# Attention scores in two products: the causal mask's product behind both instead of between them

## The chip, the cores and the metric

The kernel runs on one core of one Trainium2 chip. The metric is the device time of one execution in microseconds, taken as the median of several runs. The engines' names in the profile are PE (TensorE's matmuls), PEld (TensorE's weight loads), DVE (VectorE), ACT (ScalarE), POOL (GpSimd) and SP (SyncE). L1161 is line 1161 of the kernel.

## The reference

The program is a chain of twelve residual stages over x of 1,024 tokens by 256 features, four kinds of layer, each a feed-forward stage, a mixing stage and the feed-forward stage again. Three of the twelve stages hold causal attention over the 1,024 tokens: the mixing stage of the first layer (16 heads, strictly causal, four windowed 8-wide features to a 32-wide query) and the attention ahead of both feed-forward stages of the third layer (32 heads of 64, 8 key heads). In the form that matters here:

```python
scores = jnp.einsum('bqhd,bkhd->bhqk', q, k) / np.float32(np.sqrt(HEAD_DIM))
causal = jnp.tril(jnp.ones((S, S), bool))
scores = jnp.where(causal[None, None], scores, jnp.float32(-1e+30))
attn = jax.nn.softmax(scores, -1)
o = jnp.einsum('bhqk,bkhd->bqhd', attn, v)
```

## The kernel before

All three attention stages use one class, `GroupAttention`. A group is one key head with its four query heads. Its work is cut into 32 units (`UNITS = 4 * NT`): eight tiles of 128 queries, in the order `ORDER = (4, 3, 5, 2, 6, 1, 7, 0)`, times four heads. The first attention stage has 4 groups and the other two have 8 each, so there are 20 groups and 640 units.

A unit takes one tile of 128 queries against all keys up to its own tile: 128 to 1,024 keys, in one or two blocks of up to 512 columns, and each block is one bank of `psS`. Values are held in fp32r. A float32 value is split in a first and a second part. The query operand holds both parts on its 128 partitions; `keys[0]` holds the keys' first part and `keys[1]` their second. So the scores of a block are the sum of two products in PSUM with the same stationary operand `queries` (128 by 128) and `w` moving columns, w being 256, 384 or 512. The last block of a unit, and it alone, contains the diagonal 128 by 128 square. On that square a third product is added, an identity matrix in bf16 times a mask in bf16 (0 where allowed, -1e30 where not). Before the change this third product stands between the two others (L1158, L1161, L1162). Each matmul has a weight load of its own in the trace, also where the same queries are loaded twice.

The engines work through steps written out by hand, each engine through its own queue in order:

- PE, step s: `scores` of unit s+8 (waits until the exponential of the unit two before has emptied the half of `psS`), then `turn` of unit s+4 (transposes of the probabilities, fp32, 128 columns each, L1174, waits for `scaled`), then a third of the `values` of an earlier quad (L1194), then a job of the hooks in the second and third stretch (projection L1507 or output product L1643).
- DVE: the row maximum of a unit's scores from PSUM (L1271, waits for `scored`), the reciprocal of the row sum (L1283), the second part of the transposed probabilities (L1298).
- ACT: the exponential out of PSUM with the row sum (L1224, waits for the maximum), the first part of the transposed probabilities (L1240).
- POOL: the probabilities times the reciprocal (L1257).

The semaphore `scored` is raised by the last matmul of a unit's scores. `psS` holds two units at a time.

Of the kernel before, what the change touches and what calls it, by code (L numbers as in the profile page):

```python
# [21 lines left out]
P = 128  # L22
# [109 lines left out]
class Norm:  # L132
# [99 lines left out]
    def pe(self, pe, bank):  # L232
        for half in range(NH):
            for t in range(half * 4, half * 4 + 4):
                if t % 2:
                    pe.wait_ge(self.odd_rows, t // 2 + 1)
                else:
                    pe.wait_ge(self.even_rows, t // 2 + 1)
                for k in range(KD):
                    last = self.nc.tensor.transpose(bank(half, k)[:, (t % 4) * P:(t % 4 + 1) * P],  # L240
                                                    self.rows[:, t, k * P:(k + 1) * P], self.core.ident[:])
            last.then_inc(self.turned, 1)
# [168 lines left out]
def norm_ffn(core, weights, chunks, gates_per_pair, routing=None, kind="plain", norm_weight=None):  # L411

    nc, s = core.nc, Stage(core)
    x, ident = core.x, core.ident
    quant = gates_per_pair == 0
# [399 lines left out]
def l1_scan(core):  # L825

    nc, s = core.nc, Stage(core)
    x, xnT, ident = core.x, core.xnT, core.ident
    N = 16
# [177 lines left out]
class GroupAttention:  # L1011
# [131 lines left out]
    def pe(self, pe, groups):  # L1143
        nc = self.nc

        def scores(g, n, last):
            if not self.exists(n, last):
                return
            self.hooks.before_scores(pe, g, n)
            if n >= 2:  # L1150
                pe.wait_ge(self.exped, self.UNITS * g + n - 1)
            qt, head = self.tile(n), n % 4
            which = (self.parity + n // self.UNITS) % 2
            queries, keys = self.q[which][:, head, qt * P:(qt + 1) * P], self.k[which]
            for b in range(qt // 4 + 1):
                out = self.psS[:, n % 2, b, :]
                w = min(max((qt + 1) * P - b * HALF, 2 * P), HALF)
                nc.tensor.matmul(out[:, 0:w], queries, keys[0][:, b * HALF:b * HALF + w], start=True, stop=False)  # L1158
                if b == qt // 4:
                    diagonal = out[:, qt % 4 * P:(qt % 4 + 1) * P]  # L1160
                    nc.tensor.matmul(diagonal, self.ident16[:], self.mask16[:], start=False, stop=False)  # L1161
                done = nc.tensor.matmul(out[:, 0:w], queries, keys[1][:, b * HALF:b * HALF + w],  # L1162
                                        start=False, stop=True)
            done.then_inc(self.scored, 1)

        def turn(g, n, last):
            if not self.exists(n, last):
                return
            pe.wait_ge(self.scaled, self.UNITS * g + n + 1)
            for j, c in enumerate(self.chunks(n)):  # L1170
                self.hooks.before_turn(pe, g, c)
                self.wait_empty(pe, g, c, last)
                for b in range(4 * j, min(self.blocks(n), 4 * j + 4)):
                    done = nc.tensor.transpose(self.psT[:, self.bank(c), (b % 4) * P:(b % 4 + 1) * P],  # L1174
                                               self.p[:, n % 4, b * P:(b + 1) * P], self.ident[:])
                done.then_inc(self.filled[self.bank(c)], 1)

        def values(g, s, last):

            quad, r = s // 4, s % 4  # L1180
            if s < 0 or r == 3:
                return
            blocks = self.blocks(s)
            lo, hi = r * blocks // 3, (r + 1) * blocks // 3
            if lo == 0 and hi > 0:
                latest = {self.bank(c): c for n in range(4 * quad, 4 * quad + 4) for c in self.chunks(n)}
                for bank, c in latest.items():
                    pe.wait_ge(self.emptied[bank], self.before(g, c, last) + 1)
                pe.wait_ge(self.kept, NT * g + quad + 1)
            for i in range(lo, hi):  # L1190
                b = blocks - 1 - i
                self.hooks.before_values(pe, g, quad, b)
                for m in range(2):
                    done = nc.tensor.matmul(  # L1194
                        self.psO[:], self.v[:, b, :],
                        self.pT[m][:, self.place(quad) + b, :, :].rearrange("p h w -> p (h w)"),
                        start=i == 0 and m == 0, stop=i == blocks - 1 and m == 1)
            if r == 2:
                done.then_inc(self.valued, 1)

        def start():
            scores(0, 0, False)
            scores(0, 1, False)

        def step(g, s, last):
            scores(g, s + 8, last)
            turn(g, s + 4, last)
            values(g, s, last)
            self.hooks.pe_step(pe, g, s, last)
        self.run(pe, groups, start, step)  # L1210
# [120 lines left out]
class Splits(Hooks):  # L1331

    PIECES = ((None, 1), (None, 0), (0, 1), (1, 1), (0, 0), (1, 0))
    ROUND_AT = {6: (0,), 8: (1,), 10: (2,), 12: (3,), 15: (4,), 18: (5,)}
    SPLIT_AT = {7: 0, 11: 2, 14: 3, 17: 4, 20: 5}
# [97 lines left out]


class L2Hooks(Splits):

# [411 lines left out]
def l0_attention(core):  # L1863

    nc, s = core.nc, Stage(core)  # L1870
    x, xnT, ident = core.x, core.xnT, core.ident
    G, NB, W, H = 4, 8, 4, 16
# [228 lines left out]
def l2_delta_inputs(core, d):  # L2101

    nc, s = core.nc, Stage(core)
    xnT, ident = core.xnT, core.ident
    H, DK, CT = d.H, d.DK, d.CT
# [211 lines left out]


def l2_delta_chunks(core, d):

    nc, s = core.nc, Stage(core)  # L2330
# [466 lines left out]
def l2_delta(core):  # L2797
    d = Delta(core)
    l2_delta_inputs(core, d)
    l2_delta_chunks(core, d)  # L2800
    d.memory.close()


def program(nc, dram, stages=STAGES):
    core = Core(nc, dram)
    with ExitStack() as stack:
# [17 lines left out]
        for stage in stages:  # L2824
            if stage == "l0f":
                norm_ffn(core, "l0_ffn", 6, 0)
            if stage == "l1f":
                norm_ffn(core, "l1_ffn", 20, 2, ("l1_router", 16, 4, 0.8, 4, 0.2))
            if stage == "l3f":
                norm_ffn(core, "l3_ffn", 16, 1, ("l3_router", 8, 2, 1.0, 0, 0.0))  # L2830
            if stage == "l0a":
                layernorm(core)
                l0_attention(core)
            if stage == "l1a":
                layernorm(core)
                l1_scan(core)
            if stage == "l2f":
                l2_attention(core)
                norm_ffn(core, "l2_ffn", 32, 1, ("l2_router", 16, 4, 1.0, 0, 0.0), "rms", "l2_ff_ln_w")
            if stage == "l2a":  # L2840
                layernorm(core)
                l2_delta(core)
            if stage == "l3a":
                layernorm(core)
                l3_attention(core)
# [114 lines left out]
```

## Time and profile before

| what | value |
|---|---|
| median of 3 runs | 3817.97 us (3817.18 to 3822.41) |
| the profiled execution's own time | 3819.36 us |
| its span | 3817.3 us |
| PE busy | 3310.2 us (87%) |
| DVE busy | 2474.8 us (65%) |
| ACT busy | 1965.0 us (51%) |
| POOL busy | 1693.1 us (44%) |
| granted clock of TensorE, mean | 0.948 |

Terms of a sum come from the profiled execution and are laid against its 3819.36 us; the median of the runs is 1.4 us below that. Busy time of PE and PEld overlap, since weights are loaded while an earlier matmul streams. Starts of matmuls are recorded and their ends are modelled, so the distance from one start to the next is the safer reading, and a recorded start can be earlier than the time at which the columns really begin to stream.

### The profile page before, as it was taken

How to read it: one execution, taken by the hardware profiler on the slowest of the kernel's cores; microseconds unless marked ns; L12 is line 12 of the kernel's file. 1: busy time of each engine (PE TensorE's matmuls, PEld its weight loads, DVE VectorE, ACT ScalarE, POOL GpSimd, SP SyncE). 2: the span in 40 equal slices, each digit the busy share in tenths (PEclk: the TensorE clock that was granted, in tenths of full speed). 3: DMA queues.
4: the chain of work that ended last, by engine and by line, in shares of the span. 5: the costliest groups of instructions: out<-in, count | busy, mean ns of one | idle time of the engine just before them, and what ended most of it. 6: DMA issues, size and time to landing. Idle time of an engine off the chain costs nothing. (4 is left out here: it accounts for less than half of the span.)

```text
span 3817.3 us, 55139 instructions
## 1 busy us (share of the span) xinstructions
PE 3310.2 (87%) x16736; PEld 2550.3 (67%) x16736; DVE 2474.8 (65%) x4877; ACT 1965.0 (51%) x3957; POOL 1693.1 (44%) x1293
## 2 busy tenths in 40 slices
PE   5798698479898989988995999789889987998979
PEld 4566576148566666666883899666666666886767
DVE  4687554865487878875557565477778875555554
ACT  3787433334376767764333333266667774334333
POOL 1666211742366666752212555376666662221111
PEclk8899899899899999999998999799999998999989
DMA  2000231333101111103320000110111102332232
GB/s 75 22 31 2 73 109 58 132 102 118 57 25 28 30 28 27 27 4 116 110 83 26 1 1 1 40 27 25 25 28 30 30 9 90 112 108 83 73 95 75
DMA packets 81186, 204.05 MB, mean 53 GB/s; under 512 B 17179, under 2 KB 20379, under 8 KB 80662
## 3 DMA queue, kind: packets, MB, share of 16 engines
q1 hardware_dynamic: 80774, 200.74, 16.9%
q8 instruction: 129, 2.11, 0.2%
q14 instruction: 139, 1.14, 0.1%
q10 hardware_dynamic: 144, 0.07, 0.0%
HBM read 170.86 MB, written 4.69 MB: 46 GB/s over the span
## 5 line engine op out<-in xcount | busy, mean ns | idle before, releaser
L1257 POOL TENSOR_TENSOR probs<-probs,row_inverse 128x640 f32<-128x640 f32 (+7 forms) x640 | 737.6, 1158 | 539.3 <-DVE row_inverse L1283 528.9
L549 PE MATMUL psUp<-xnT_part,weights_part 128*128 128x512 f32 x3456 | 832.6, 390 | 3.7 <-DVE hidden L702 2.5
L549 PEld LDWEIGHTS psUp<-xnT_part,weights_part 128*128 128x128 f32 x3456 | 649.8, 188 | 141.1 <-issue 3.2
L526 POOL TENSOR_TENSOR weights_part<-weights,weights_part 128x768 fp32r<-128x768 f32 x136 | 251.0, 1849 | 1006.6 <-ACT weights_part L605 1006.6
L1271 DVE TENSOR_REDUCE neg_max<-psS 128x1 f32<-128x640 f32 (+7 forms) x640 | 477.1, 746 | 146.6 <-PE psS L1162 145.0
L1298 DVE TENSOR_TENSOR probsT_part<-psT,probsT_part 128x512 fp32r<-128x512 f32 (+1 forms) x960 | 502.9, 551 | 92.0 <-ACT probsT_part L1240 80.6
L1240 ACT ACTIVATE probsT_part<-psT 128x512 fp32r<-128x512 f32 (+1 forms) x960 | 436.4, 491 | 215.9 <-PE psT L1174 212.6
L1224 ACT ACTIVATE probs<-psS,neg_max 128x640 f32<-128x640 f32 (+7 forms) x640 | 475.5, 743 | 102.7 <-DVE neg_max L1271 84.0
L1158 PE MATMUL psS<-k_part,q_parts 128*128 128x512 f32 (+1 forms) x960 | 414.7, 432 | 113.3 <-ACT probs L1224 74.5
L1174 PE MATMUL psT<-ident,probs 128*128 128x128 f32 x2880 | 444.8, 279 | 39.0 <-POOL probs L1257 30.4
L559 PE MATMUL psDown<-hidden_part,weights_part 128*128 128x512 f32 x1728 | 448.9, 397 | 32.2 <-DVE hidden_part L722 32.2
L1194 PE MATMUL psO<-probsT_part,v_parts 128*128 128x512 f32 x1440 | 443.0, 423 | 26.1 <-DVE probsT_part L1298 22.9
L623 ACT ACTIVATE hidden_part<-hidden 128x512 fp32r<-128x512 f32 x296 | 187.1, 632 | 454.5 <-DVE hidden L717 424.9
L707 DVE TENSOR_TENSOR prod<-psUp,silu 128x512 f32<-128x512 f32 x272 | 188.1, 692 | 341.2 <-ACT silu L616 341.2
L559 PEld LDWEIGHTS psDown<-hidden_part,weights_part 128*128 128x128 f32 x1728 | 330.1, 192 | 107.6 <-issue 23.3
L1174 PEld LDWEIGHTS psT<-ident,probs 128*128 128x128 f32 x2880 | 346.6, 142 | 76.4 <-issue 28.6
L1162 PE MATMUL psS<-k_part,q_parts 128*128 128x512 f32 (+1 forms) x960 | 396.0, 413 | 0.0
L722 DVE TENSOR_TENSOR hidden_part<-hidden,hidden_part 128x512 fp32r<-128x512 f32 x296 | 205.3, 694 | 209.3 <-ACT hidden_part L623 209.3
L1158 PEld LDWEIGHTS psS<-k_part,q_parts 128*128 128x128 f32 x960 | 186.3, 194 | 192.9 <-ACT probs L1224 80.2
L616 ACT ACTIVATE silu<-psUp 128x512 f32<-128x512 f32 x272 | 162.4, 597 | 265.7 <-PE psUp L549 265.1
L1194 PEld LDWEIGHTS psO<-probsT_part,v_parts 128*128 128x128 f32 x1440 | 243.1, 192 | 71.7 <-issue 29.8
L717 DVE TENSOR_TENSOR hidden<-prod,gates 128x512 f32<-128x512 f32 x272 | 200.3, 736 | 16.6 <-DVE prod L707 4.9
(315 smaller groups left out, 4841.0 us busy)
## 6 DMA issues: line engine op xcount, KB each, us to landing
gates<-gate_rows SPq DMA_DIRECT2D x136, 512.0 KB, 4.0
weights<-in_l_ffn SPq DMA_DIRECT2D x148, 384.0 KB, 4.4
qk_swapped<-qk_raw SPq DMA_DIRECT2D x384, 64.0 KB, 2.0
bc_broadcast<-bc_rows SPq DMA_DIRECT2D x32, 512.0 KB, 4.4
w_group<-in_l_wgroup SPq DMA_DIRECT2D x16, 384.0 KB, 3.2
q_whole<-q_steps SPq DMA_DIRECT2D x32, 128.0 KB
w_o_group<-in_l_wo SPq DMA_DIRECT2D x16, 256.0 KB, 3.2
rope<-in_l_rope SPq DMA_DIRECT2D x2, 1024.0 KB, 5.4
```

The lines of the kernel that those rows point to most:

```text
L526: nc.gpsimd.tensor_tensor(w[1][:, j, :], wt[:, j, :], w[0][:, j, :].bitcast(F32), ALU.subtract).then_inc(w_split, 1)
L549: last = nc.tensor.matmul(psU[:, u % 2, g, :], wp[:, j, g * D + k * P:g * D + (k + 1) * P], xp[:, k, cols(half)], start=n == 0, stop=n == ...
L559: last = nc.tensor.matmul(psD[:, 2 * half + k, :], wp[:, j, 2 * D + k * P:2 * D + (k + 1) * P], hp[:, u % 2, :], start=opening and n == 0, ...
L1158: nc.tensor.matmul(out[:, 0:w], queries, keys[0][:, b * HALF:b * HALF + w], start=True, stop=False)
L1162: done = nc.tensor.matmul(out[:, 0:w], queries, keys[1][:, b * HALF:b * HALF + w], start=False, stop=True)
L1174: done = nc.tensor.transpose(self.psT[:, self.bank(c), (b % 4) * P:(b % 4 + 1) * P], self.p[:, n % 4, b * P:(b + 1) * P], self.ident[:])
L1194: done = nc.tensor.matmul(self.psO[:], self.v[:, b, :], self.pT[m][:, self.place(quad) + b, :, :].rearrange("p h w -> p (h w)"), start=i = ...
L1224: nc.scalar.activation(self.p[:, n % 4, 0:w], scores[:, 0:w], ACT.Exp, bias=self.negmax[:, at:at + 1], accum_out=self.rowsum[:, at:at + 1] ...
L1240: nc.scalar.activation(out, in_, ACT.Copy).then_inc(self.first[self.bank(c)], 1)
L1257: self.nc.gpsimd.tensor_tensor(self.p[:, n % 4, 0:w], self.p[:, n % 4, 0:w], self.rinv[:, at:at + 1].to_broadcast([P, w]), ALU.mult).then_ ...
L1271: nc.vector.tensor_reduce(self.negmax[:, at:at + 1], scores[:, 0:self.blocks(n) * P], AX.X, ALU.max, negate=True).then_inc(self.maxed, 1)
L1298: nc.vector.tensor_tensor(out, in_, first.bitcast(F32), ALU.subtract).then_inc(self.emptied[self.bank(c)], 1)
```

## The change

In the last block of each unit, the product of the mask moves from between the two products of the queries to behind both. The second product of such a block no longer ends the accumulation, the mask's product does, and it also raises `scored`. Number, operands and sizes of the matmuls are as before. The other hunks of the diff only take out blank lines.

```diff
@@ -1155,12 +1145,13 @@
             for b in range(qt // 4 + 1):
                 out = self.psS[:, n % 2, b, :]
                 w = min(max((qt + 1) * P - b * HALF, 2 * P), HALF)
+                diagonal = b == qt // 4
                 nc.tensor.matmul(out[:, 0:w], queries, keys[0][:, b * HALF:b * HALF + w], start=True, stop=False)
-                if b == qt // 4:
-                    diagonal = out[:, qt % 4 * P:(qt % 4 + 1) * P]
-                    nc.tensor.matmul(diagonal, self.ident16[:], self.mask16[:], start=False, stop=False)
                 done = nc.tensor.matmul(out[:, 0:w], queries, keys[1][:, b * HALF:b * HALF + w],
-                                        start=False, stop=True)
+                                        start=False, stop=not diagonal)
+                if diagonal:
+                    done = nc.tensor.matmul(out[:, qt % 4 * P:(qt % 4 + 1) * P], self.ident16[:], self.mask16[:],
+                                            start=False, stop=True)
             done.then_inc(self.scored, 1)
```

## Rows read from the trace of the kernel before

**Rows 1.** Stretches: length; busy us of PE, PEld, DVE, ACT, POOL; clock, DMA, GB/s.

```profile
108.50:385.50 277.00, 243.70 (x1376) 183.93 (x1374) 216.83 (x521) 216.03 (x499) 186.00 (x152) 0.97 0.05 17
1046.00:1720.60 674.60, 606.77 (x3170) 444.61 (x3168) 528.23 (x1187) 465.25 (x1072) 433.74 (x375) 0.98 0.10 24
2490.00:3161.00 671.00, 605.43 (x3146) 442.06 (x3147) 522.93 (x1173) 461.89 (x1065) 438.92 (x378) 0.98 0.10 24
```

**Rows 2.** TensorE's waits in the second stretch (us, times, longest).

```profile
PE psS L1158 <- ACT probs L1224: 23.1, 34, 1.2
PE psT L1174 <- POOL probs L1257: 13.9, 8, 2.0
PE psT L1643 <- DVE oT L1601: 10.6, 8, 1.5
```

**Rows 3.** The same in the first stretch.

```profile
PE psS L1158 <- ACT probs L1224: 19.7, 35, 1.3
```

**Rows 4.** Line 1271: what it waited for (us, times), then who waited for it.

```profile
  PE psS L1162: 145.0, 170
...
  ACT probs L1224: 84.0, 132
```

**Rows 5.** Matmuls by line and shape (count, busy us, mean ns).

```profile
L1162 PE MATMUL psS<-k_part,q_parts 128*128 128x512 f32 x480 | 208.0, 433 | 0.0
...
L1161 PE MATMUL psS<-mask_bf,ident_bf 128*128 128x128 bf16 x640 | 149.6, 234 | 0.0
...
L1162 PE MATMUL psS<-k_part,q_parts 128*128 128x256 f32 x320 | 120.9, 378 | 0.0
```

**Rows 6.** Weight loads by line (count, busy us, mean ns).

```profile
L1174 PEld LDWEIGHTS psT<-ident,probs 128*128 128x128 f32 x2880 | 346.6, 142 | 76.4 <-issue 28.6 <-DVE probsT_part L1298 22.4 <-POOL probs L1257 8.2
...
L1162 PEld LDWEIGHTS psS<-k_part,q_parts 128*128 128x128 f32 x960 | 195.3, 203 | 19.2 <-issue 10.8
L1158 PEld LDWEIGHTS psS<-k_part,q_parts 128*128 128x128 f32 x960 | 186.3, 194 | 192.9 <-ACT probs L1224 80.2 <-issue 72.8 <-POOL q_parts L1586 9.0
...
L1161 PEld LDWEIGHTS psS<-mask_bf,ident_bf 128*128 128x128 bf16 x640 | 62.6, 98 | 128.0 <-issue 116.8
```

**Rows 7.** Timeline of matmuls in one 1,024-key unit (start us, length us).

```profile
1615.55 0.40 PE L1162 MATMUL psS<-k_part,q_parts 128*128 128x512 f32 x1
1615.78 0.40 PE L1158 MATMUL psS<-k_part,q_parts 128*128 128x512 f32 x1
1616.02 0.23 PE L1161 MATMUL psS<-mask_bf,ident_bf 128*128 128x128 bf16 x1
1616.06 0.48 PE L1162 MATMUL psS<-k_part,q_parts 128*128 128x512 f32 x1
1616.38 0.38 PE L1174 MATMUL psT<-ident,probs 128*128 128x128 f32 x2
```

**Rows 8.** Timeline of the weight loads of that unit.

```profile
1615.20 0.19 PEld L1158 LDWEIGHTS psS<-k_part,q_parts 128*128 128x128 f32 x1 [0.44 <-ACT probs L1224]
1615.31 0.19 PEld L1162 LDWEIGHTS psS<-k_part,q_parts 128*128 128x128 f32 x1
...
1616.02 0.10 PEld L1161 LDWEIGHTS psS<-mask_bf,ident_bf 128*128 128x128 bf16 x1 [0.28 <-issue]
1616.02 0.20 PEld L1162 LDWEIGHTS psS<-k_part,q_parts 128*128 128x128 f32 x1
1616.17 0.35 PEld L1174 LDWEIGHTS psT<-ident,probs 128*128 128x128 f32 x2
```

**Rows 9.** Timeline of matmuls in one unit of 256 columns.

```profile
1183.51 0.28 PE L1158 MATMUL psS<-k_part,q_parts 128*128 128x256 f32 x1
1183.64 0.23 PE L1161 MATMUL psS<-mask_bf,ident_bf 128*128 128x128 bf16 x1
1183.68 0.36 PE L1162 MATMUL psS<-k_part,q_parts 128*128 128x256 f32 x1
1183.88 1.16 PE L1174 MATMUL psT<-ident,probs 128*128 128x128 f32 x7
```

## The prediction

> **What bounds the kernel now.** Only the three attention stretches hold the lines of the change, so the first view is the table of busy time by stretch [rows 1]. They are 277, 675 and 671 us long, 1,623 us in all, and hold 640 units; a unit is 2.2 us in the first and 2.6 us in the others. In each of them PE is busy for 88 to 90% of the time, DVE for 78%, ACT for 69 to 78%, POOL for 64 to 67%, and the granted clock is 0.97 to 0.98. PE comes first, but "busy" counts modelled ends, so the second view is the list of PE's waits. In the second stretch PE waited 23.1 us for exponentials, 13.9 us for POOL's scaled probabilities and 10.6 us for the output rows, some 48 us of 675, 7% [rows 2]; in the first it waited 19.7 us of 277 for exponentials, 7% [rows 3]. The rest of the time PE had something to do. So PE's order of work mostly sets the pace, and in some steps it is the loop from the scores through the maximum and the exponential back to the emptied half of `psS`: the maximum waited 170 times in 640 for the scores, and the exponential 132 times for the maximum [rows 4].
>
> The third view is the timeline of one unit, matmuls and weight loads, since the change moves one short matmul among longer ones. The reader is to look at starts. From one product of 512 columns to the next of the same kind it takes 0.23 us [rows 7]. Around the mask it goes: first product to mask 0.24, mask to second product 0.04, second product to the first transpose 0.32, together 0.60 us [rows 7]. Two products without the mask would be 0.46, so the mask costs 0.14 us, though its 128 columns are a quarter of what streams in 0.23, some 0.06. The rest is the load behind it. The second product's queries are loaded only once the mask's matmul has started (1616.02) [rows 8]; this load is 203 ns long on the mean [rows 6], and 0.06 us of streaming cannot cover it. The row of the second product says the same: it lasts 0.48 us where an undisturbed one lasts 0.40, so its columns begin 0.08 us after its recorded start, that is 0.12 us after the mask's start [rows 7]. With 256 columns it goes 0.13, 0.04, 0.20, together 0.37 us, and the queries' product again streams some 0.11 to 0.12 us after the mask's start [rows 9].
>
> **The change part by part.** Nothing is removed or added; per unit three matmuls and three loads change places. No wait and no DMA is added, and the only thing passed is a part of PE's own queue.
>
> First part, the second product right behind the first. Its queries are now loaded while the first product streams. With 512 columns that is the pair already in the trace, 0.23 us [rows 7]. With 256 columns the trace has no such pair. The bounds: two loads of queries start 0.11 us apart (1615.20, 1615.31) [rows 8], which is less than the 0.13 us that the first product of 256 columns takes, so it costs nothing; above, a load seen whole, 0.19 us, would make it 0.06 us longer. I take nothing, since it is the distance of loads and not their length that keeps up elsewhere.
>
> Second part, the mask behind the second product: 0.24 us after it with 512 columns, 0.13 with 256, as behind the first [rows 7, 9]. The identity's load, 98 ns on the mean, starts with the mask's matmul in both places [rows 6, 8].
>
> Third part, what stands behind the mask now. That is the load for the first transpose of the turned unit in nearly all of the 640 units. A load for a transpose is 142 ns on the mean against 203 ns for the queries behind the mask and 194 ns for the first product's [rows 6]. So it ends 0.06 us sooner, and where the queries' columns start 0.12 us after the mask, the transpose starts after 0.06 to 0.07, which is what the mask's own streaming takes. The bounds are 0.07 (fully hidden) and 0.12 (as exposed as the queries' load); I take 0.07, by the row that is about this very kind of load. The Trainium skill, "TensorE: Matmul & The Clock Gate", section "LDWEIGHTS (loading the stationary operand)", prices a load by its columns alone, P / 1.2 ns, whatever the operand; by that the transposes' load is as long as the queries', and this part gains nothing. The rows of this trace, 142 against 203 and 194 ns, speak against it.
>
> The sum of a unit, from the first product of its last block to the first transpose: with 512 columns 0.23 + 0.24 + 0.07 = 0.54 against 0.60 us; with 256 columns 0.13 + 0.13 + 0.07 = 0.33 against 0.37 us. That is 0.05 us of PE's time a unit. `scored` moves too: with 512 columns it came at 0.24 + 0.04 + 0.48 = 0.76 us after the first product's start, and now at 0.23 + 0.24 + 0.23 = 0.70; with 256 columns 0.13 + 0.04 + 0.36 = 0.53, now 0.13 + 0.13 + 0.23 = 0.49 [rows 5, 7, 9]. So the maximum can start 0.04 to 0.06 us sooner, and both outputs of PE move forward by about the same.
>
> Over some 600 units (640 without those whose transpose waits for POOL or stands elsewhere) 0.05 us makes 30 us of PE's time. How much of it reaches the end? All of it, if everything in the loop hangs on PE. Less, since 7% of PE's time is waits [rows 2, 3], and DVE at 78% and ACT at up to 78% [rows 1] work in a fixed order and have less slack with each us that PE gives back: where the next wait is for an exponential that stood in ACT's queue behind something else, nothing is gained. Bounds 0.4 and 1.0; I take 0.7, which is 21 us. 3819.4 - 21 = 3798.4 for a profiled run, and the median of the runs lies 1.4 us below: 3797. What is late next is then the exponential for `psS` (L1224) and POOL's scaling (L1257), whose waits in PE should grow.
>
> **The rivals.**
>
> The transposes' load is as exposed as the queries' load was. The loss only moves from one load to the next: 0.23 + 0.24 + 0.12 = 0.59 against 0.60 us, nothing for PE. What remains is `scored`, 0.06 us sooner, which counts where the maximum had waited for it and PE then for the exponential. PE waited so 34 times in the second stretch and 35 in the first [rows 2, 3], about 104 in all three: 104 x 0.06 = 6 us at most, half of it likely. That gives 3815, from 3811 to 3818. For it speaks that no row shows a transpose's load behind a bf16 matmul; against it the 142 ns. The price by columns of the Trainium skill ("TensorE: Matmul & The Clock Gate", "LDWEIGHTS (loading the stationary operand)") leads to this rival's time.
>
> Slower: the first load for a transpose behind the bf16 mask starts only when the mask's matmul is through. It is one mechanism at one place. The identity's load shows something like it: it isn't pulled ahead under the first product, but starts 0.24 us after it, with the mask's matmul itself [rows 7, 8]. If the transposes' load waited for the mask's whole 234 ns [rows 5], the transpose would start 0.23 + 0.06 = 0.29 us after the mask; a unit would take 0.23 + 0.24 + 0.29 = 0.76 against 0.60 us, or 0.55 against 0.37, some 0.17 more: 600 x 0.17 x 0.7 = 71 us, from 3818 to 3889. It decides from a distance of 0.12 us on. If it waited only for the end of the streaming, the transpose would come at about 0.12, which is the first rival. Against it: the queries' load starts in the same 0.01 us as the mask's matmul [rows 8].
>
> The saving is eaten by the clock. A granted clock of 0.98 is 4% of the time at 1.2 GHz, some 27 us of the second stretch, 71 us over all three with the first's 0.97 [rows 1]. If PE's longer waits made that share half as large again, 35 us more at half speed would cost some 18 us: 3815. To be slower than before it would have to double. Against it: the longest of the listed waits are 1 to 2 us, and they grow only by what was saved.
>
> **How the numbers follow.** Chances: 0.66 for the forecast, 0.20 for the first rival, 0.07 for the slower one, 0.07 for the clock or another order of ACT and DVE that eats the saving. The forecast's own range is 0.4 x 30 to 1.0 x 30 us, 3788 to 3807. The range for 8 in 10 takes in the first rival and the larger saving of steps in which the sooner `scored` counts too: 3786 to 3817. A measurement of this kernel tells about 0.2%, 7.6 us, from no change. Faster by more than that: nearly all of the forecast, 0.65, and a quarter of the first rival, 0.05, so 0.70. Within it: 0.21. Slower: 0.09.
>
> **What would show it.** In the trace of the changed kernel, the second product of 256 columns 0.12 to 0.13 us behind the first, and of an undisturbed length, about 0.28 us; the load of the second product 188 to 194 ns, not 203; the mask's matmul followed by a transpose with 0.07 us between the starts (0.12 would be the first rival, near 0.3 the slower one); the maximum's wait shifted to the mask's matmul, and shorter in the sum than 145 us; a PE whose busy time falls by some 30 us and whose waits for exponentials and POOL grow by some 10. The prediction is wrong if the distance behind the mask is 0.12 us or more, if the product of 256 columns waits for its load, or if PE's waits take up the whole saving.

## The result, and the profile after

The changed kernel takes 3799.82 us (median of 5 runs, 3796.29 to 3803.08) against 3817.97 us before (median of 5, 3812.18 to 3822.41). The ratio is 0.9952, 95% interval 0.994 to 0.9964: 18 us faster, where 21 were forecast. A second measurement of the same kernel beside three experiments gave 3799.36 us, ratio 0.9955 (0.994 to 0.997).

The page's first part, for the whole span of 3801.2 us (busy us, share of the span, instructions):

```profile
PE 3279.7 (86%) x16736; PEld 2543.0 (67%) x16736; DVE 2472.7 (65%) x4877; ACT 1959.5 (52%) x3957; POOL 1691.5 (44%) x1293
```

PE's busy time fell from 3310.2 to 3279.7 us with the same 16,736 matmuls. The other rows are within 8 us of what they were.

The three attention stretches, with the columns of [rows 1]:

```profile
108.00:382.50 274.50, 238.38 (x1375) 182.15 (x1373) 216.68 (x521) 214.84 (x499) 185.40 (x152) 0.98 0.05 17
1047.00:1714.00 667.00, 592.16 (x3168) 439.87 (x3166) 527.04 (x1187) 462.25 (x1072) 433.14 (x375) 0.99 0.10 24
2484.00:3148.00 664.00, 592.95 (x3153) 439.13 (x3153) 523.25 (x1179) 462.17 (x1069) 439.48 (x379) 0.98 0.10 24
```

They are 275, 667 and 664 us long against 277, 675 and 671: 17.1 us less in all. These borders are read by eye. From the first product of scores to the last product of values of each stretch, by recorded starts, the three make 1632.2 us against 1651.4, 19.2 us less, with PE busy for 1442.0 us against 1476.3, 34.3 less; the rest of the span is 3.0 us longer in this execution and 1.1 us shorter in that of the second measurement. So the gain lies in the attention stretches. The granted clock is 0.98 to 0.99 in them, where it was 0.97 to 0.98.

The timeline of a unit of 1,024 keys (start us, length us), which answers to [rows 7]:

```profile
1611.26 0.40 PE L1149 MATMUL psS<-k_part,q_parts 128*128 128x512 f32 x1
1611.49 0.40 PE L1150 MATMUL psS<-k_part,q_parts 128*128 128x512 f32 x1
1611.73 0.23 PE L1153 MATMUL psS<-mask_bf,ident_bf 128*128 128x128 bf16 x1
1611.80 0.39 PE L1165 MATMUL psT<-ident,probs 128*128 128x128 f32 x2
```

From the first product (1611.26) to the second 0.23, to the mask 0.24, to the first transpose 0.07: 0.54 us, where it was 0.60. Over the units of 1,024 keys the medians of these distances are 229, 230 and 67 ns (the middle one is 228 to 239 from unit to unit, 238 in the median when the units of 512 keys are counted in). From the first product to the second transpose, the reading that also holds what is left of the wait for weights, the median fell from 699 to 645 ns. The second product lasts 0.40 us and no longer 0.48: its columns begin at its recorded start.

The weight loads of the same unit answer to [rows 8]:

```profile
1611.26 0.19 PEld L1150 LDWEIGHTS psS<-k_part,q_parts 128*128 128x128 f32 x1
1611.72 0.10 PEld L1153 LDWEIGHTS psS<-mask_bf,ident_bf 128*128 128x128 bf16 x1 [0.28 <-issue]
1611.74 0.20 PEld L1165 LDWEIGHTS psT<-ident,probs 128*128 128x128 f32 x2
```

The second product's queries are loaded while the first one streams (with a start of 1611.26, the first product's own). The identity's load still starts only with the mask's matmul, and the transposes' loads start right behind it.

A unit of 256 columns, against [rows 9]:

```profile
1608.85 0.28 PE L1149 MATMUL psS<-k_part,q_parts 128*128 128x256 f32 x1
1608.97 0.28 PE L1150 MATMUL psS<-k_part,q_parts 128*128 128x256 f32 x1
1609.09 0.23 PE L1153 MATMUL psS<-mask_bf,ident_bf 128*128 128x128 bf16 x1
1609.15 0.61 PE L1165 MATMUL psT<-ident,probs 128*128 128x128 f32 x4
```

0.12, 0.12 and 0.06 us, together 0.30, where it was 0.37. To the second transpose the median, over units whose block of 256 columns is their second, fell from 472 to 420 ns, and with 384 columns from 586 to 538.

By line and shape, matmuls and then weight loads (count, busy us, mean ns), against [rows 5] and [rows 6]:

```profile
L1150 PE MATMUL psS<-k_part,q_parts 128*128 128x512 f32 x480 | 192.4, 401 | 0.0
...
L1153 PE MATMUL psS<-mask_bf,ident_bf 128*128 128x128 bf16 x640 | 148.8, 233 | 0.0
...
L1150 PE MATMUL psS<-k_part,q_parts 128*128 128x256 f32 x320 | 91.5, 286 | 0.0
```

```profile
L1165 PEld LDWEIGHTS psT<-ident,probs 128*128 128x128 f32 x2880 | 312.7, 142 | 69.4 <-issue 28.6 <-DVE probsT_part L1289 26.2 <-POOL probs L1248 9.8
...
L1150 PEld LDWEIGHTS psS<-k_part,q_parts 128*128 128x128 f32 x960 | 185.2, 193 | 51.9 <-issue 22.0
...
L1153 PEld LDWEIGHTS psS<-mask_bf,ident_bf 128*128 128x128 bf16 x640 | 62.2, 97 | 83.9 <-issue 69.0
```

The second product is 32 ns shorter with 512 columns (401 against 433) and 92 ns shorter with 256 (286 against 378; the modelled length held the wait for its weights). The queries' load is 193 ns on the mean, no longer 203, and the transposes' is 142 as before, also behind the mask.

PE's waits over the whole kernel (us, times, longest), before and then after:

```profile
PE psS L1158 <- ACT probs L1224: 74.5, 105, 4.6
...
PE psT L1174 <- POOL probs L1257: 30.4, 18, 2.1
...
PE psO L1194 <- DVE probsT_part L1298: 22.9, 29, 2.1
...
PE psT L1174 <- DVE probsT_part L1298: 7.1, 25, 0.5
```

```profile
PE psS L1149 <- ACT probs L1215: 77.3, 106, 4.1
...
PE psT L1165 <- POOL probs L1248: 32.8, 18, 2.3
...
PE psO L1185 <- DVE probsT_part L1289: 27.3, 34, 2.1
...
PE psT L1165 <- DVE probsT_part L1289: 10.3, 35, 0.5
```

The four together grew from 134.9 to 147.7 us, by 12.8. The row maximum's waits, against [rows 4]:

```profile
  PE psS L1153: 136.9, 169
```

The maximum waited 136.9 us for the scores, which now end with the mask, and 145.0 before. Where it waits for them, it starts 0.06 us sooner after the unit's first product than before: the medians are 0.97 us against 1.03 with a last block of 256 columns behind a full one, and 1.18 against 1.25 with 1,024 keys.

### The profile page after: what moved, and what is told of

The parts are those of the page before. It is cut to its first block and busy times, and to the rows that moved or that the text cites. A ratio compares the mean times of both kernels' runs of the same rounds, so it can differ in the third digit from the quotient of the medians.

```text
span 3801.2 us, 55139 instructions
## 1 busy us (share of the span) xinstructions
PE 3279.7 (86%) x16736; PEld 2543.0 (67%) x16736; DVE 2472.7 (65%) x4877; ACT 1959.5 (52%) x3957; POOL 1691.5 (44%) x1293
## 5 line engine op out<-in xcount | busy, mean ns | idle before, releaser
L1262 DVE TENSOR_REDUCE neg_max<-psS 128x1 f32<-128x640 f32 (+7 forms) x640 | 476.7, 745 | 137.3 <-PE psS L1153 136.9
L1149 PE MATMUL psS<-k_part,q_parts 128*128 128x512 f32 (+1 forms) x960 | 412.4, 430 | 116.9 <-ACT probs L1215 77.3
L1165 PE MATMUL psT<-ident,probs 128*128 128x128 f32 x2880 | 446.3, 278 | 45.3 <-POOL probs L1248 32.8
L1185 PE MATMUL psO<-probsT_part,v_parts 128*128 128x512 f32 x1440 | 445.4, 425 | 31.6 <-DVE probsT_part L1289 27.3
L551 PEld LDWEIGHTS psDown<-hidden_part,weights_part 128*128 128x128 f32 x1728 | 329.6, 192 | 107.5 <-issue 23.3
L1165 PEld LDWEIGHTS psT<-ident,probs 128*128 128x128 f32 x2880 | 312.7, 142 | 69.4 <-issue 28.6
L1150 PE MATMUL psS<-k_part,q_parts 128*128 128x512 f32 (+1 forms) x960 | 331.3, 352 | 0.0
L1149 PEld LDWEIGHTS psS<-k_part,q_parts 128*128 128x128 f32 x960 | 184.4, 192 | 195.2 <-ACT probs L1215 83.5
L1150 PEld LDWEIGHTS psS<-k_part,q_parts 128*128 128x128 f32 x960 | 185.2, 193 | 51.9 <-issue 22.0
```

Of the source, the lines that this page charges most:

```text
L551: last = nc.tensor.matmul(psD[:, 2 * half + k, :], wp[:, j, 2 * D + k * P:2 * D + (k + 1) * P], hp[:, u % 2, :], start=opening and n == 0, ...
L1185: done = nc.tensor.matmul(self.psO[:], self.v[:, b, :], self.pT[m][:, self.place(quad) + b, :, :].rearrange("p h w -> p (h w)"), start=i = ...
L1262: nc.vector.tensor_reduce(self.negmax[:, at:at + 1], scores[:, 0:self.blocks(n) * P], AX.X, ALU.max, negate=True).then_inc(self.maxed, 1)
```

## The experiments

Each was timed against the kernel before on the same chip; the medians of before in the two sets were 3817.34 and 3817.28 us. Two theories of the gain stood against each other first. Theory A: the gain is PE's, since the load behind the short mask product is now a short one. Theory B: the gain is the semaphore `scored`, which comes 0.05 us sooner.

**A long load behind the mask.** The first transpose of each turned unit becomes an ordinary product with the identity, first in the changed order, then in the order before:

```diff
-                    done = nc.tensor.transpose(turned, probs, self.ident[:])
+                    if b == 0:
+                        done = nc.tensor.matmul(turned, probs, self.ident[:], start=True, stop=True)
+                    else:
+                        done = nc.tensor.transpose(turned, probs, self.ident[:])
```

> The changed order, but the first transpose of each turned unit is an ordinary fp32 product with the identity (same operands, same 128 columns), so that its weight load is of the long kind (about 190 ns in place of 140) and nothing else moves. Theory A (the gain is the short load that now stands behind the mask): the distance from the mask to the turned unit's first matmul goes from 0.07 to about 0.12 us, `scored` stays where the change put it, and most of the 18 us is lost again: 3811 to 3818 us. Theory B (the gain is that `scored` comes 0.05 us sooner and the maximum with it): the time stays within 3 us of the changed kernel, about 3800 us.

> The same ordinary product in place of each turned unit's first transpose, in the order before the change. Its load lies under the second product's streaming there. Both theories: no change against before, 3814 to 3822 us. If it costs more than 5 us, the ordinary product has a cost of its own besides its load, and the run with it in the changed order must be read less that cost.

Measured: 3845.29 us (ratio 1.0079, 1.0067 to 1.0091) in the changed order, 3846.15 us (1.0073, 1.006 to 1.0086) in the order before. Both missed their expectations (3811 to 3818 and 3814 to 3822 us), as the ordinary product costs 29 us by itself. The rows say why. The line has 1,280 matmuls for 640 products; an ordinary fp32 product is issued as two, each with a load. First in the changed order (start, length; then by form: count, busy, mean ns):

```profile
1191.06 0.40 PE L1150 MATMUL psS<-k_part,q_parts 128*128 128x512 f32 x1
1191.30 0.23 PE L1153 MATMUL psS<-mask_bf,ident_bf 128*128 128x128 bf16 x1
1191.37 0.44 PE L1167 MATMUL psT<-ident,probs 128*128 128x128 f32 x2
1191.64 0.27 PE L1169 MATMUL psT<-ident,probs 128*128 128x128 f32 x1
```

```profile
L1167 PE MATMUL psT<-ident,probs 128*128 128x128 f32 x1280 | 286.5, 306 | 31.3 <-POOL probs L1251 29.7 <-DVE probsT_part L1292 1.6
```

and in the order before:

```profile
1192.35 0.23 PE L1161 MATMUL psS<-mask_bf,ident_bf 128*128 128x128 bf16 x1
1192.39 0.36 PE L1162 MATMUL psS<-k_part,q_parts 128*128 128x256 f32 x1
1192.60 0.38 PE L1176 MATMUL psT<-ident,probs 128*128 128x128 f32 x2
1192.82 0.83 PE L1178 MATMUL psT<-ident,probs 128*128 128x128 f32 x6
```

```profile
L1176 PE MATMUL psT<-ident,probs 128*128 128x128 f32 x1280 | 252.0, 279 | 30.4 <-POOL probs L1260 29.1 <-DVE probsT_part L1301 1.0
```

So the times can't be set against 3800 and 3817, but they can be set against each other, since both hold the same instructions. In the order before, the pair takes 0.22 us to the next transpose (1192.60 to 1192.82); in the changed order 0.27 (1191.37 to 1191.64), 0.05 more, and the line's busy time is 286.5 against 252.0 us. (The two units shown differ in width; from the pair on that makes no difference.) What the reordering saved between the products is lost again behind the mask: from a unit's first product to the transpose behind the pair, the medians of the two orders are within 5 ns of each other for every width; with a last block of 256 columns behind a full one they are 1,046 and 1,045 ns. The two kernels differ by 0.9 us, inside their intervals, though in the changed order `scored` still comes as early as the change made it (where the maximum waits for it, it starts 0.97 us after the unit's first product against 1.03, and 1.19 against 1.25). That is what theory A says of the order and not what theory B says: without a short load behind the mask the reordering is worth little here, 0.9 us by the medians and 3.1 us by the stretches of the two profiled executions (1678.5 against 1681.6), of the 18.

**The block with the diagonal first.** A second way to put a load of queries behind the mask, with no instruction added. In the 320 units of two blocks, the blocks change places:

```diff
-            for b in range(qt // 4 + 1):
+            for b in reversed(range(qt // 4 + 1)):
```

> The changed kernel, but units of two blocks (half of the 640) do the block with the diagonal first, so that behind the mask's product stands a load of queries, the long kind, and not a load for a transpose. No instruction is added. Theory A (the kind of the load behind the mask decides): 0.12 us from the mask to the next product's columns in those 320 units, 320 x 0.05 = 16 us of PE's time lost again, at the share of 0.4 to 0.6 seen so far 6 to 10 us: 3806 to 3810 us. Theory C (what counts is only that the mask doesn't stand between two products of one block): 3800 us, as the changed kernel.

Measured: 3811.89 us, ratio 0.9985 (0.9975 to 0.9994), 12.5 us more than the changed kernel beside it. That is on theory A's side and a little above its 3806 to 3810; theory C, by which only a mask between two products of one block costs, gave 3800. The rows of such a unit:

```profile
1601.60 0.23 PE L1153 MATMUL psS<-mask_bf,ident_bf 128*128 128x128 bf16 x1
1601.64 0.48 PE L1149 MATMUL psS<-k_part,q_parts 128*128 128x512 f32 x1
1601.95 0.39 PE L1150 MATMUL psS<-k_part,q_parts 128*128 128x512 f32 x1
1602.18 0.49 PE L1165 MATMUL psT<-ident,probs 128*128 128x128 f32 x3
```

Mask to product 0.04, product to product 0.31, together 0.35 us where 0.07 and 0.23 would stand: 0.05 us, in half of the units. The mask here stands behind both products of its block, as in the change, so it isn't the place in the block that decides but what follows. This run by itself doesn't part theory A from theory B: `scored` is raised by a product of 512 columns again in those units, and where the maximum waits for it, it starts 1.03 and 1.25 us after the unit's first product, as in the kernel before. Only the pair with the ordinary product holds the two apart.

**Mask and identity in fp32r.** The same shapes, in the changed order and in the order before:

```diff
-        self.ident16 = s.sb("ident_bf16", [P, P], BF16)
-        self.mask16 = s.sb("mask_bf16", [P, P], BF16)
+        self.ident16 = s.sb("ident_fp32r", [P, P], F32R)
+        self.mask16 = s.sb("mask_fp32r", [P, P], F32R)
```

> The changed kernel with identity and mask in fp32r in place of bf16, same shapes. The bf16 identity's load started only with the mask's matmul, 0.24 us behind the product; the queries' loads in fp32r are pulled ahead under the product before. If it is the kind of load that does this, the identity's load now starts with the second product; the distances change by under 0.01 us and the time by at most 4 us: 3796 to 3803 us. If the fp32r load, 0.19 us, isn't hidden, the distance to the mask or behind it grows by 0.05 us: 3812 to 3819 us.

> The kernel before, with identity and mask in fp32r. If the bf16 weights ahead of it made the queries' load late, the 0.12 us behind the mask shrink towards 0.07 and the time falls to about 3800 us without any reordering. If the short product is simply too short to hide a load of the long kind (theory A), the distance stays and the time is that of before, 3814 to 3821 us.

Measured: 3797.86 us (0.9947, 0.9933 to 0.9962) in the changed order, 1.5 us under the changed kernel beside it, inside the intervals and as expected; to the second transpose the medians are 9 to 16 ns shorter with 384 and 512 columns, where under 10 were expected, and as before with 256. In the order before 3810.8 us (0.9986, 0.9977 to 0.9996), 6.5 us faster than before; neither of the two answers that were expected. Matmuls and loads of a unit in the order before, with the fp32r mask:

```profile
1615.26 0.40 PE L1158 MATMUL psS<-k_part,q_parts 128*128 128x512 f32 x1
1615.49 0.22 PE L1161 MATMUL psS<-mask_fp32r,ident_fp32r 128*128 128x128 f32 x1
1615.55 0.45 PE L1162 MATMUL psS<-k_part,q_parts 128*128 128x512 f32 x1
1615.84 0.38 PE L1174 MATMUL psT<-ident,probs 128*128 128x128 f32 x2
```

```profile
1615.26 0.19 PEld L1161 LDWEIGHTS psS<-mask_fp32r,ident_fp32r 128*128 128x128 f32 x1
1615.50 0.19 PEld L1162 LDWEIGHTS psS<-k_part,q_parts 128*128 128x128 f32 x1
```

The identity is now loaded with the first product's start (1615.26) and no longer with the mask's. Product to mask is 0.23, mask to second product 0.06, to the transpose 0.29: 0.58 us in place of 0.60; to the second transpose the medians are 685 against 699 ns. The queries' load behind the mask is of its undisturbed length again, 0.19 us. So some 0.014 us a unit belonged to the bf16 load; the rest of the exposure stays as long as the order does.

**What PE's time is worth.** Once less and once more of the mask. Without the mask's product, so with no mask applied at all:

```diff
-                if diagonal:
-                    done = nc.tensor.matmul(out[:, qt % 4 * P:(qt % 4 + 1) * P], self.ident16[:], self.mask16[:],
-                                            start=False, stop=True)
```

> The changed kernel without the mask's product; left out of the computation is the mask, so the causal square of each unit isn't masked. PE gives back 0.07 us a unit more, 43 us in all, and `scored` also comes 0.07 us sooner. If PE's time reaches the end as it did in the change (18 us of some 31, a share of 0.6), the time is about 3800 - 26 = 3774 us. If the change's gain was something that the order did once and PE is no longer what sets the pace, it is 3790 to 3798 us.

and with the product issued twice behind both:

```diff
                 if diagonal:
+                    nc.tensor.matmul(out[:, qt % 4 * P:(qt % 4 + 1) * P], self.ident16[:], self.mask16[:],
+                                     start=False, stop=False)
                     done = nc.tensor.matmul(out[:, qt % 4 * P:(qt % 4 + 1) * P], self.ident16[:], self.mask16[:],
                                             start=False, stop=True)
```

> The changed kernel with the mask's product issued twice behind the two products (masked scores get -2e30, the others nothing, so the result is the same). The trace has no pair of bf16 matmuls; the distance between them is at least 0.055 us (128 columns) and at most 0.12 (as exposed as the queries' load was). With a share of 0.6 that is 640 x 0.055 x 0.6 = 21 us to 46 us more: 3821 to 3846 us. If PE had slack at each unit, less than 10 us more.

Measured: 3778.7 us without the mask (0.989, 0.9876 to 0.9905), near the 3774 of a share of 0.6; 3820.87 us with two (1.0013, 1.0004 to 1.0021), at the lower end of what was expected. A unit without the mask, and one with two of them:

```profile
1602.72 0.39 PE L1150 MATMUL psS<-k_part,q_parts 128*128 128x512 f32 x1
1602.95 0.38 PE L1162 MATMUL psT<-ident,probs 128*128 128x128 f32 x2
```

```profile
1606.18 0.23 PE L1153 MATMUL psS<-mask_bf,ident_bf 128*128 128x128 bf16 x1
1606.25 0.22 PE L1155 MATMUL psS<-mask_bf,ident_bf 128*128 128x128 bf16 x1
1606.31 0.94 PE L1167 MATMUL psT<-ident,probs 128*128 128x128 f32 x7
```

Without it, second product to transpose is 0.23 us (0.24 + 0.07 in the changed kernel); over all units the second transpose comes 0.073 us sooner, 47 us in 640 units, for 21 us of time. The second mask is 0.07 us behind the first and the transpose 0.06 behind that; to the second transpose the medians grow by 54 to 62 ns, 37 us of PE's time, for 21 us. In neither direction does all of PE's time reach the end.

| edit | PE's time by distances, us | time, us | share | PE busy in the stretches, us | their length, us | share |
|---|---|---|---|---|---|---|
| the change, against before | -33 | -18.2 | 0.55 | -34.3 | -19.2 | 0.56 |
| no mask, against changed | -47 | -21 | 0.45 | -42.1 | -21.6 | 0.51 |
| mask twice, against changed | +37 | +21 | 0.57 | +31.2 | +19.9 | 0.64 |
| diagonal first, against changed | +16 | +12.5 | 0.8 | +23.3 | +16.0 | 0.69 |
| two matmuls for the first transpose, against before | +71 | +28.8 | 0.41 | +49.2 | +30.2 | 0.61 |

PE's time is the units times the change in the median distance to the second transpose: 640 x 0.051, x 0.073 and x 0.057 us, and 640 x 0.111 for the second matmul of the pair; for the fourth row it is 320 x 0.05, which the distances over the whole unit give as well. The last three columns are from the profiled executions, one of each kernel, between the first product of scores and the last product of values of the three stretches. The rows without a kernel beside them on the same chip (the second and the third) take 3799.8 as the changed kernel's time and are good to some 3 us. By the distances the share is lower the larger the edit. By busy time it lies between 0.51 and 0.69, and falls with the size much less (0.56 and 0.51 for what gets faster, 0.69, 0.64 and 0.61 for what gets slower), so how steep the fall is isn't settled. A half to two thirds is what both readings allow for edits of 30 to 50 us.

## Why the prediction was right, and where it missed

The first product and the second: forecast 0.23 us with 512 columns and 0.13 with 256, with no wait for the second load. Measured 0.229 and 0.118. The upper bound, 0.06 us more with 256 columns, did not come.

The mask behind the second product: forecast 0.24 and 0.13, measured 0.230 (0.238 with the units of 512 keys) and 0.122.

The transposes' load behind the mask, the step on which the forecast rested: forecast 0.07 us from the mask to the transpose, bounds 0.07 and 0.12. Measured 0.067, and by the first transpose's length (280 ns, later ones 273) and the second's start (115 ns, later ones 109) another 0.006 us is left. The two experiments that put a long load there show the upper bound's case: 0.05 us more behind the mask, and the order's gain gone.

The sum of a unit: forecast 0.05 us, measured 0.052, 0.048 and 0.054 with 256, 384 and 512 columns; 33 us over all units by the distances, 30.5 by the page's busy time, against 30.

The share that reaches the end: forecast 0.7, measured 0.55 by the distances, or 0.6 of the busy time. This is the term that was mis-sized, and it makes the 3 us between 3797 and 3799.8. One of its grounds was too low as well: the 48 us of waits, 7% of the second stretch, are three entries of the list. All of its entries make 66 us, 10%, which is what a PE that is busy for 90% leaves. The largest of those passed over, for the kernel before in that stretch, was

```profile
PE psO L1194 <- DVE probsT_part L1298: 8.1, 11, 2.1
```

which is DVE's, the engine whose waits then grew most.

What is late next: forecast the exponential and POOL's scaling, some 10 us more of waits. The waits grew by 12.8 us, but only 5.2 of them there (74.5 to 77.3 and 30.4 to 32.8). The larger part, 7.6 us, is PE waiting for DVE's second parts of the transposed probabilities, ahead of the values (22.9 to 27.3) and ahead of the next transposes (7.1 to 10.3). I named ACT and POOL, and DVE, the fullest of the three at 78%, was missing. That is a step that the prediction had wrong, though the size of the growth, some 10 us, was about right.

`scored`: it does come sooner, and the maximum's waits fell from 145.0 to 136.9 us. The first rival put 3 us on this alone, up to 6. The pair with the ordinary product, where it is all that the order leaves, shows 0.9 us, with intervals of some 5 us to either side of each, and 3.1 us in the stretches of the profiled executions. So most of the 18 us is PE's; whether 0 or a few us of them are `scored`'s stays open.

The rivals: the equally exposed load and the load that waits for the mask's end are both excluded by the 0.067 us. The clock didn't fall; it is 0.949 over the span, 0.948 before. Two ends of ranges are off by 1 us by the prediction's own terms (3818 - 12 is 3806 and not 3807, 3818 - 6 is 3812 and not 3811); nothing hangs on them.

The price by columns of the Trainium skill ("TensorE: Matmul & The Clock Gate", section "LDWEIGHTS (loading the stationary operand)") would have given the first rival. The trace disagrees: both loads are of 128 columns, but the transposes' takes 142 ns and the queries' 193, and behind the same mask the transposes' leaves 0.07 us and the queries' 0.12.

## What to carry to other kernels

A short matmul hides only a short weight load (here 128 columns hid one of 0.14 us but for 0.006, and not one of 0.19). Before moving one, list what load stands behind it in each order and how long its kind is in the trace; of the places tried here the best is ahead of the short kind, and the end of a block isn't safe by itself if the next block's load is a long one. And take PE's time at a half to two thirds here, even with PE 88 to 90% busy: of the 34 us that it gave back in the stretches, 15 came back as idle time, 12.8 of them in the four waits for ACT, POOL and DVE.

## What the runs showed of the hardware

- Weight loads of 128 by 128 have kinds: about 0.19 us for fp32r and for an ordinary fp32 product, 0.14 for an fp32 transpose, 0.10 for bf16. Behind the bf16 product of 128 columns, the 0.14 one is hidden but for 0.006 us and the 0.19 one leaves 0.05 us, for the queries and for the ordinary product alike.
- The bf16 load isn't pulled ahead here: behind a product of 512 columns it starts 0.24 us after it, with its own matmul, and the queries' load behind it is 203 ns long on the mean. In fp32r the identity's load starts under the product before (1615.26 for a matmul at 1615.49), and in the order before the change the second transpose comes 0.014 us sooner.
- An ordinary fp32 product is two matmuls with two loads, 0.11 us each; the transpose of the same operand by the same identity is one of 0.11 us.
- A second bf16 product with the same weights, right behind the first, costs 0.057 us, about a quarter of the 0.23 us that a product of 512 columns takes.
